# Cross-attention with experts on one core: in each attention slot, the first group of filler products moves ahead of the turn of the probabilities

### What does this kernel compute?

```python
x = x + xattn(layernorm(x), ctx, mask)          # x: 16 x 112 x 512, ctx: 16 x 375 x 512
x = x + ffn(layernorm(x))                       # router, 8 experts, one shared expert

def xattn(h, enc, mask):                        # over all 16 batch entries
    q = rmsnorm((h @ Wq + bq).reshape(b, s, 16, 128)) * qn_w
    k = rmsnorm((enc @ Wk + bk).reshape(b, se, 4, 128)) * kn_w
    v = (enc @ Wv + bv).reshape(b, se, 4, 128)
    # each k and v head serves 4 query heads
    scores = einsum('bhsd,bhed->bhse', q, k) / sqrt(128) + mask
    out = einsum('bhse,bhed->bhsd', softmax(scores), v)
    return out.transpose(0, 2, 1, 3).reshape(b, s, 2048) @ Wo
```

### What does the change do?

In `slot` on TensorE, `fill(b, g, 0)` is issued ahead of `turn_p(s - 1)` and no longer behind it. Nothing else differs: the same instructions, buffers, waits and semaphores, and the other engines' order is as it was.

```diff
             def slot(b, g, s):
                 score(b, g, s, (0, 1))
+                fill(b, g, 0)
                 if s > 0:
                     turn_p(s - 1)
-                fill(b, g, 0)
                 score(b, g, s, (2, 3))
                 fill(b, g, 1)
                 if g > 0 and b < B - 1:
```

### What did one profiled run look like?

One profiled execution on the slowest core, in us unless ns is written; L12 is line 12 of the kernel. 1 busy time (PEld: TensorE's weight loads), 2 busy tenths in 40 slices (PEclk: granted clock), 3 DMA queues, 4 the chain that ended last, 5 costly groups with the idle time before them and its releaser, 6 DMA issues.

```text
span 1366.2 us, 22072 instructions
## 1 busy us (share of the span) xinstructions
PE 1326.9 (97%) x6791; PEld 1119.6 (82%) x6791; DVE 1001.1 (73%) x2565; ACT 817.1 (60%) x2281; POOL 284.8 (21%) x380
## 2 busy tenths in 40 slices
PE   7899998999999999999999999999999999999997
PEld 5688876888888888888888888888887887777775
DVE  7697756888888878887888877544436344999996
ACT  5575555667777767666666665322212123998995
POOL 3343442111111111111111120000001010233433
PEclk9999999999999999999999999999999999999998
DMA  6756744448433333232333334464325543886331
GB/s 216 236 168 202 204 124 139 138 152 230 102 98 84 104 92 96 84 104 67 99 90 98 104 90 122 150 200 131 117 84 209 184 173 116 238 231 166 80 77 37
DMA packets 245919, 185.65 MB, mean 136 GB/s; under 512 B 111032, under 2 KB 207916, under 8 KB 245803
## 3 DMA queue, kind: packets, MB, share of 16 engines
q1 hardware_dynamic: 230728, 152.79, 37.9%
q10 hardware_dynamic: 9378, 18.49, 4.2%
q0 software_dynamic: 5696, 12.97, 3.9%
HBM read 119.70 MB, written 66.35 MB: 136 GB/s over the span
## 4 chain that ended last, share of the span: by engine, by line
PE 76%; issue 10%; POOL 5%; DVE 5%; ACT 2%; DMA 0%; POOLq 0%; ACTq 0%; DVEq 0%; SPq 0%
PE score_ps L304 11%; PE score_ps L306 11%; PE score_ps L305 10%; PE o_ps L304 5%; PE o_ps L306 5%; PE o_ps L305 5%; PE k_ps L304 4%; PE k_ps L306 4%; PE k_ps L305 4%; PE pT_ps L1688 4%; POOL small L1162 4%; PE v_ps L304 2%; PE v_ps L305 2%; PE v_ps L306 2%; PE turn_ps L1688 2%
## 5 line engine op out<-in xcount | busy, mean ns | idle before, releaser
L1314 ACT ACTIVATE probs<-probs,small 112x375 f32<-112x375 f32 x256 | 155.6, 609 | 81.2 <-DVE small L1484 77.8
L1479 DVE CUSTOM_DVE_ANT_0 probs<-score_ps,mask_sb 112x375 f32<-112x375 f32 x256 | 139.8, 546 | 48.0 <-PE score_ps L306 44.9
L436 DVE TENSOR_TENSOR chunk_lo<-expert_sb,chunk_hi 128x512 fp32r<-128x512 f32 x248 | 157.6, 686 | 10.4 <-ACT chunk_hi L431 8.7
L431 ACT CAST chunk_hi<-expert_sb 128x512 fp32r x248 | 144.2, 620 | 20.9 <-PE o_ps L306 11.2
L1168 POOL TENSOR_SCALAR small<-small 125x4 f32<-125x4 f32 x48 | 9.3, 193 | 469.7 <-ACT k_squares L1250 469.4
L1250 ACT ACTIVATE k_squares<-k_sb 125x128 bf16<-125x128 f32 x192 | 57.1, 298 | 75.2 <-DVE k_sb L1421 75.2
L1492 DVE TENSOR_SCALAR probs<-probs,small 112x375 f32<-112x375 f32 x256 | 94.7, 413 | 4.6
L304 PE MATMUL score_ps<-kT_hi,qT_hi 128*112 128x376 f32 x256 | 85.8, 335 | 1.9 <-DVE qo_lo L1414 1.8
L305 PE MATMUL score_ps<-kT_lo,qT_hi 128*112 128x376 f32 x256 | 85.4, 333 | 0.0
L306 PE MATMUL score_ps<-kT_hi,qT_lo 128*112 128x376 f32 x256 | 85.3, 333 | 0.0
L1345 ACT CAST pT_hi<-pT_ps 125x448 fp32r<-125x448 f32 x128 | 61.9, 532 | 33.3 <-PE pT_ps L1688 33.3
(11 more groups left out here) (253 smaller groups left out, 3869.1 us busy)
## 6 DMA issues: line engine op xcount, KB each, us to landing
q_hi<-qo_hi SPq DMA_DIRECT2D x56, 256.0 KB, 2.3
q_lo<-qo_lo SPq DMA_DIRECT2D x56, 256.0 KB, 2.8
qT_hi<-q_hi SPq DMA_DIRECT2D x64, 224.0 KB, 3.2
qT_lo<-q_lo SPq DMA_DIRECT2D x64, 224.0 KB, 3.5
attended<-o_sb SPq DMA_DIRECT2D x64, 224.0 KB, 2.4
at_raw<-attended SPq DMA_DIRECT2D x14, 1024.0 KB, 5.5
ctx_raw<-ctxT SPq DMA_DIRECT2D x14, 750.0 KB, 4.8
xs_rows<-zeros SPq DMA_DIRECT2D x4, 1344.0 KB
```

Of the source, the lines that this page charges most:

```text
L431: nc.scalar.copy(chunk_part[k % RING][0][:], chunk_of(held, k)).then_inc(chunk_hi, 1)
L436: nc.vector.tensor_tensor(chunk_part[k % RING][1][:], chunk_of(held, k), chunk_part[k % RING][0][:].bitcast(F32), ALU.subtract).then_inc(c ...
L1314: nc.scalar.activation(probs[s % 2][0:S, h, :], probs[s % 2][0:S, h, :], ACT.Exp, bias=neg_top[:, h:h + 1], accum_out=total[:, h:h + 1]).t ...
L1479: nc.vector.tensor_tensor_reduce(probs[s % 2][0:S, h, :], score_ps[h % 2][0:S, 0:SE], mask_sb[:], 1.0, LOWEST, ALU.add, ALU.max, top[:, h: ...
```

### How long did it take before?

| | before |
|---|---|
| median of 3 runs | 1369.13 us (1367.81 to 1371.21) |
| profiled execution, its own time | 1367.94 us |
| its span, first to last instruction | 1366.2 us |
| PE busy | 1326.9 us (97%) |
| PEld busy | 1119.6 us (82%) |
| DVE busy | 1001.1 us (73%) |
| ACT busy | 817.1 us (60%) |
| POOL busy | 284.8 us (21%) |
| mean granted TensorE clock | 0.993 |

### Faster or slower?

Change in run time: +1.0%.

| | before | changed |
|---|---|---|
| median | 1369.84 us (4 runs) | 1383.66 us (4 runs, 1381.17 to 1385.48) |
| ratio to before | | 1.0103, 95% interval 1.0089 to 1.0116 |
| profiled execution, its own time | 1367.94 us | 1383.67 us |
| its span | 1366.2 us | 1381.9 us |
| PE busy | 1326.9 us | 1329.9 us |

The kernel became 13.8 us slower. The profiled executions lie 15.7 us apart, and what follows divides those 15.7 us.

The account below looks back on a forecast made before the run. The prediction took TensorE to bound the attention slots, so only new or removed TensorE waits count. It summed +14.0 + 2.0 - 4.6 = +11.4 us to 1380.5 us, range 1375 to 1387 us.

Parts of the forecast that it names:

- That TensorE bounds these slots and can't regain a wait: Attention slots: TensorE busy 100.00 of 100 us, so only a new or removed TensorE wait moves the time.
- 14 slots at 1.0 us each: Slots g = 0 of b = 1 to 14: first k filler waits 1.0 us for v_lo to free k_ps, +14.0 us.
- +2.0 us for a later v_lo in four slots: Four g = 0 slots among 5 to 20: exponentials start behind a later turn, v_lo may slip half a microsecond.
- -4.6 us for the turn's wait: The turn's five waits for normalized probabilities, 4.6 us in all, are covered by the filler in front.
- Elsewhere 0: Elsewhere the turn comes 1.2 to 1.4 us later, but turned parts still seem ready in time: 0 us.
- The outcome on the other side: VectorE reads v_lo's bank sooner, wait about 0.3 us, removed 4.6 us cancels 4.2: 1369 us; within 0.3% 0.05, faster 0.03.

### Why was the prediction right, and which of its terms were off?

**The main cause.** The change cost 13.8 us (1369.84 to 1383.66 us) because in the slots with g = 0, the first of the four slots of a batch entry, TensorE now reaches the k projection 1.2 us earlier, at a moment when the bank it writes, `k_ps`, still holds the last v tile, whose low part VectorE has not read out. Before, the turn of the probabilities (12 transposes, 1.2 us) ran in that time. The wait for the low part went from 1.0 us in one slot to 16.6 us in 15, and 14 of these slots grew by 18.5 us together between the two profiled executions, which lie 15.7 us apart; turn waits that went away gave 4.3 us back. With the filler ahead of the turn taken from products that write another bank, and the turn behind six products all the same, the kernel took 1365.96 us, 17.7 us less than the changed one. With the new order in the other 48 slots alone it took 1366.01 us, with the new order in the g = 0 slots alone 1389.21 us.

**That TensorE bounds these slots and can't regain a wait: right.** It had been busy 100.00 of 100 us amid the slots and was busy 97.05 afterwards; the slots behind a longer one kept their length, 9.80 to 9.84 us, in g = 1 of b = 1 to 14.

**14 slots at 1.0 us each: the place was right, the size too small.** The slots grew by 1.19 to 1.21 us in ten of the 14. The prediction took the time from TensorE's arrival (667.14) to the end of v_lo, VectorE's making of that low part (668.14), in the trace of before, named a hand-over and gave it nothing. In the changed kernel's trace the product starts 0.14 us after v_lo ends (638.42 to 638.56). And one more step between products is wide. The first product behind the stop is followed after 0.31 us (638.56 to 638.87) where 0.23 is usual. The same 0.31 us stood there before without any stop, behind the transposes of the turn (668.37 to 668.68); now the turn has the first score product behind it, which is followed after 0.25 us where 0.17 is usual. PE before, then after:

```profile
668.37 0.47 PE L304 MATMUL k_ps<-wk_hi,ctx_hi 128*125 128x512 f32 x1
668.68 0.39 PE L305 MATMUL k_ps<-wk_lo,ctx_hi 128*125 128x512 f32 x1
```

```profile
641.26 0.41 PE L304 MATMUL score_ps<-kT_hi,qT_hi 128*112 128x376 f32 x1
641.51 0.33 PE L305 MATMUL score_ps<-kT_lo,qT_hi 128*112 128x376 f32 x1
```

So there are two wide steps of 0.08 us where there was one, and 1.0 + 0.14 + 0.08 = 1.22. The row's bracket (0.99 us idle) shows less than the loss, because PE's busy time reaches 0.16 us past the moment at which the next product would have started. So 14.0 should have been 16.9 us.

**+2.0 us for a later v_lo in four slots: near in size, and the traces bear the reason out in the main.** The g = 0 slots of b = 2 to 4 grew by 1.67 to 1.71 us and that of b = 5 by 1.41, 1.6 us in all above 1.21 each; v_lo ends 2.45 to 2.50 us into them, where it ended at 2.02 (b = 5: 2.17). The prediction put this down to exponentials that start behind a later turn. With only the g = 0 slots changed these slots grew by 1.22 to 1.24 us (b = 5: 1.14) and the extra was gone; it needs the new order in the slots before them. VectorE after, around the start of the g = 0 slot of b = 2 (313.41), then of b = 6 (476.28), which comes behind the splitting of the output weights:

```profile
307.23 1.16 DVE L1546 TENSOR_TENSOR pT_lo<-pT_ps,pT_hi 125x448 fp32r<-125x448 f32 x2
...
313.27 0.69 DVE L1526 TENSOR_TENSOR wq_lo<-wide_raw,wq_hi 128x512 fp32r<-128x512 f32 x1
...
314.07 0.74 DVE L1492 TENSOR_SCALAR probs<-probs,small 112x375 f32<-112x375 f32 x2
314.73 0.54 DVE L1479 CUSTOM_DVE_ANT_0 probs<-score_ps,mask_sb 112x375 f32<-112x375 f32 x1
```

```profile
470.08 1.16 DVE L1546 TENSOR_TENSOR pT_lo<-pT_ps,pT_hi 125x448 fp32r<-125x448 f32 x2 [0.91 <-ACT pT_hi L1345]
...
476.32 0.74 DVE L1492 TENSOR_SCALAR probs<-probs,small 112x375 f32<-112x375 f32 x2
477.14 0.55 DVE L1479 CUSTOM_DVE_ANT_0 probs<-score_ps,mask_sb 112x375 f32<-112x375 f32 x1
```

In both, the low parts of the turned probabilities start 6.2 us ahead of the g = 0 slot, where they started 7.5 us ahead of it before, and the last normalizing (L1492) ends 0.6 us later in relation to that slot. Ahead of b = 6 no wait had gone away, so there the later turn alone does this, and it costs nothing: the normalizing ends 0.78 us in, and the first maximum starts at 0.86 as before. Ahead of b = 2 the output weights take another 0.69 us; the normalizing ends at 1.40, and the maximum and v_lo slip by some 0.45 us. There VectorE itself comes free no more than 0.05 us before ScalarE's part is ready, and the turn's wait of 0.8 us is gone from the same slots, so a part of the slip may be work of VectorE that the wait used to make room for. No run has the one without the other there, and the share of each stays open.

**-4.6 us for the turn's wait: right that it goes, near in sum by luck, and partly given back.** The wait vanished from the list. The slots that held four of its five times, 0.8 us each (g = 3 of b = 1 to 4), went from 10.88 to 9.81 us, 4.3 us in all or 1.07 each, for 3.2 us listed. The fifth, 1.4 us in slot 1, shows only as 0.5 us over slots 0 and 1. One of the four, in PE's timeline before:

```profile
304.39 1.12 PE L1688 MATMUL pT_ps<-ident,probs 112*125 112x112 f32 x8 [0.80 <-DVE probs L1492]
```

But VectorE stays late in the slots 5 to 20. It shows in the g = 2 slots (+1.2 us, where the scores of head 3 wait for the bank of head 1), which the prediction had counted as 0, and in the g = 0 slots.

**"Elsewhere 0": missed by 1.7 us.** Besides those 1.2 us, slot 60 grew by 0.5 us: its first filler, now earlier, waits 0.58 us for the low part of the attention output. Outside the slots 5 to 20 the 0 was right for the turned parts: in the slots 21 to 59 with g = 1, 2, 3 the turn came 1.4 us later and no slot changed by more than 0.05 us.

By measured terms the sum is +16.9 + 1.6 + 1.2 + 0.5 - 4.3 - 0.5 (slots 0 and 1) + 0.2 = +15.6 us between the two profiled executions, against 11.4 predicted and 13.8 between the medians. The two errors that mattered, the price of a restart (+2.9 us) and the small new waits (+1.7 us), went the same way; that the forecast lies nearer to the 13.8 us of the medians than to the 15.7 us that the terms divide is luck. The outcome on the other side, a wait of 0.3 us that the removed waits cancel, needed v_lo some 0.7 us earlier. With v_lo made ahead of the maximum it came 0.5 us earlier, the wait was still 0.48 us, and the kernel took 1375.22 us, slower than before.

The Trainium skill, "Perfetto Trace Analysis", section Optimizing Tensor Performance, says that independent matmul groups should rotate through different PSUM banks (those that TensorE writes), so that one bank is read out while the next group's products run. These runs agree: with six filler products ahead of the turn either way, those that wrote a free bank made the kernel 17.7 us faster than those that wrote the bank still being read. The section Identifying the Most-Contended Engine of "Perfetto Trace Analysis" in the Trainium skill says that matmul busy time is no good measure of how close a kernel is to its limit. Here PE busy rose by 3.0 us over the span with the same 6791 products, while the kernel became slower.

### What carries over to other kernels?

Before moving a group of products ahead of another on a saturated engine, look up what the moved group waits for and when that was done, not only what the delayed group feeds: an instruction group can be the cover of somebody else's wait. Price a new wait from the start of the next instruction without it to the start with it, not by the idle time in brackets; here that was 1.21 us against 1.0. If filler is wanted in front, choose the one whose bank and operands are ready first, and look for a semaphore wait that asks for more than the bank needs.

### What was not expected of the hardware?

A short stop costs more than it shows: 0.8 us of listed wait ahead of the turn was worth 1.07 us of slot, and 0.99 us ahead of the filler 1.21 us. The first filler product behind a stop took 0.47 us instead of 0.39 to 0.40, and its follower came 0.08 us late. The same 0.47 us and 0.08 us stand behind the 12 transposes of the turn in the kernel before, where nothing waits, so they are no sign of a stop.

The first slot can't be used to price anything. In both kernels it holds waits of 1.7 to 1.8 and of 1.0 us, and the granted clock over 235 to 240 us was 0.66 before and 0.50 after, where 0.50 is the level of 1.2 GHz against 2.4. Slot 0 differed from before by +0.99 us in the changed kernel, by +1.36 and -0.21 us in two other kernels with the same order in it (new order in the g = 0 slots alone, and filler ahead of the turn from another bank), so the 1.4 us of turn wait in slot 1 that went away isn't seen cleanly.
